# Self-attention inside a two-layer transformer kernel: weighing two units behind, the causal cut on GpSimd, fewer accumulated probabilities, folded reciprocals, loads issued by ScalarE

### What is the reference?

```python
scale = HD ** (-0.5)
scores = jnp.einsum('bhqd,bhkd->bhqk', q, k) * scale
mask = jnp.tril(jnp.ones((sq, sk), bool))
scores = jnp.where(mask, scores, -jnp.inf)
w = jax.nn.softmax(scores, axis=-1)
out = jnp.einsum('bhqk,bhkd->bhqd', w, v)
```

### Which lines change?

- TensorE weighs unit g-2 instead of g-1, after the second score of unit g, and the items of a unit are spread 1/4, 0, 1/4, 1/2 over its four scores instead of evenly.
- The mask matmul onto the scores of a diagonal unit is gone. GpSimd sets the upper triangle of `pt` to zero with one select per diagonal unit, and the weighing waits for it.
- Of the off-diagonal units of a chunk GpSimd adds up 2 of 4, 5 of 8 and 7 of 12 instead of 4 of 4, 8 of 8 and 10 of 12. The others get a set of ones matmuls of their own.
- The denominators are folded by DMA into 128x16, inverted in one short instruction, written to DRAM and spread back by DMA. The last chunk is inverted whole.
- The loads of queries, keys and values after the first group are issued by ScalarE instead of SyncE. `wait` became `wait_ge` in places where the value is always positive. `SC` is 2, the constant that stood there before.

```diff
-    PT, QR, MP, AR, SR = 6, 4, 2, 2, 3
...
+    PT, QR, MP, SC, AR, SR = 6, 4, 2, 2, 2, 3
...
+    SUMMED = {1: (1, 1, 0, 0), 2: (2, 2, 1, 0), 3: (2, 2, 2, 1)}
...
     def summed_of(q):
-        return [k for k in order_of(q) if not is_diagonal(q, k)][:10]
+        off = [k for k in order_of(q) if not is_diagonal(q, k)]
+        return [k for i, k in enumerate(off) if i % q < SUMMED[q][i // q]]
...
         width = (CH - start_of(q, k)) / CH
-        return 900 * width + 960 * width + (200 + 960 * width if is_diagonal(q, k) else 100)
+        return 950 * width + 1200 * width + (860 * width if k not in summed_of(q) else 0)
...
+    left_at = {first_unit[wq] + 2: n for n, wq in enumerate(CHUNKS[1:])}
+    cut_number = {g: n for n, g in enumerate(g for g, (w, q, k) in enumerate(UNITS) if is_diagonal(q, k))}
...
 
     def parts(g):
         todo = STEPS[g]
-        return [todo[len(todo) * h // HG:len(todo) * (h + 1) // HG] for h in range(HG)]
+        cuts = [0] + [len(todo) * share // 4 for share in (1, 1, 2, 4)]
+        return [todo[cuts[h]:cuts[h + 1]] for h in range(HG)]
...
+        dens = st.sb("dens", [P, 2, CH // DH])
...
-        sc = st.psum("sc", [P, 2, BANK])
+        sc = st.psum("sc", [P, SC, BANK])
...
+        def load_q(eng, n):
+            w, q = CHUNKS[n]
+            toks = slice((w // G) * S + q * CH, (w // G) * S + q * CH + CH)
+            for part, kind in Q_PARTS:
+                eng.dma_start(raw32(qs[part * DH:part * DH + DH, n % QR]),
+                              heads(kind, w, toks)).then_inc(q_loaded[n % QR], 16)
...
+                def fold_den(n):
+                    sp.wait_ge(den_left, n + 1)
+                    for h in range(HG):
+                        sp.dma_start(dens[h * DH:h * DH + DH, n % 2, :],
+                                     total[h * DH:h * DH + 1, n % 2, :].rearrange("o (r c) -> o r c", r=DH)
+                                     ).then_inc(dens_loaded[n % 2], 16)
+
+                def unfold_den(n):
+                    sp.wait_ge(inverse_done, n + 1)
+                    sp.dma_start(inverse_rows[n % 2:n % 2 + 1, :].rearrange("o (p c) -> (o p) c", p=P),
+                                 dens[:, n % 2, :]).then_inc(rows_back[n % 2], 16)
+
+                def spread_den(n):
+                    sp.wait_ge(rows_back[n % 2], (n // 2 + 1) * 16)
+                    for h in range(HG):
+                        sp.dma_start(total[h * DH:h * DH + DH, n % 2, :],
+                                     inverse_rows[n % 2:n % 2 + 1, h * CH:h * CH + CH].to_broadcast([DH, CH])
+                                     ).then_inc(inverse_spread[n % 2], 16)
...
                     if q == 0:
-                        load_v(0)
+                        load_v(sp, 0)
                 put_row(0)
                 row_chunks = {row_at[wq]: n for n, wq in enumerate(CHUNKS)}
-                for g, (w, q, k) in enumerate(UNITS):
-                    n = chunk_of(w, q)
-                    at = g - first_unit[w, q]
-                    if at == 1 and n >= 1 and n + QR - 1 < len(CHUNKS):
-                        wait(sp, scored, first_unit[w, q] * HG)
-                        load_q(n + QR - 1)
-                    if at == 2 and q == 0 and w + 1 < NW:
...
+                for g in range(len(UNITS)):
                     for i in STEPS[g]:
                         if i in row_chunks:
                             put_row(row_chunks[i])
-                    if at == 3 and n >= 1:
-                        store(n - 1)
+                    if g in left_at:
+                        fold_den(left_at[g])
+                    if g - 3 in left_at:
+                        unfold_den(left_at[g - 3])
+                    if g - 4 in left_at:
+                        spread_den(left_at[g - 4])
+                    if g - 6 in left_at:
+                        store(left_at[g - 6])
...
+                def cut_unit(g):
+                    w, q, k = UNITS[g]
+                    block_ = pt[:, g % PT, :, start_of(q, k):start_of(q, k) + P]
+                    pool.wait_ge(exp_done, g * HG + HG)
+                    pool.affine_select(out=block_, in_=block_, compare_op=ALU.is_ge, fill=0.0, base=0,
+                                       pattern=[[0, HG], [1, P]], channel_multiplier=-1).then_inc(cut, 1)
...
                 def leave(n):
-                    wait(pool, inverse_done, (n + 1) * TT)
+                    if n == len(CHUNKS) - 1:
+                        pool.wait_ge(inverse_done, n + 1)
+                    else:
+                        pool.wait_ge(inverse_spread[n % 2], (n // 2 + 1) * HG * 16)
                     pool.tensor_tensor(att[:, n % 2, :], att[:, n % 2, :], total[:, n % 2, :],
                                        ALU.mult).then_inc(att_done, 1)
...
+                    if is_diagonal(q, k):
+                        cut_unit(g)
+                    if g - 5 in left_at:
+                        leave(left_at[g - 5])
...
+                def invert(n):
+                    dve.wait_ge(dens_loaded[n % 2], (n // 2 + 1) * HG * 16)
+                    dve.reciprocal(dens[:, n % 2, :], dens[:, n % 2, :]).then_inc(inverse_done, 1)
...
+                for g in range(len(UNITS)):
+                    for lot in parts(g):
                         for i in lot:
                             read(i)
-                        if at in (1, 2) and part % 2 and n >= 1:
-                            invert(n - 1, (at - 1) * 2 + part // 2)
-                for t in range(TT):
-                    invert(len(CHUNKS) - 1, t)
+                    if g - 2 in left_at:
+                        invert(left_at[g - 2])
+                n = len(CHUNKS) - 1
+                dve.wait_ge(den_left, n + 1)
+                dve.reciprocal(total[:, n % 2, :], total[:, n % 2, :]).then_inc(inverse_done, 1)
 
             @block.scalar
             def _(act):
@@ -1516,18 +1546,19 @@
...
                     for h in range(HG):
                         exp(g, h)
-                        if n >= 1 and at == 1 and h == 0:
-                            leave_out(n - 1)
-                        if n >= 1 and at == 1 and h == 1:
-                            leave_den(n - 1)
+                        if g + 1 in left_at and h == 2:
+                            leave_out(left_at[g + 1])
+                        if g + 1 in left_at and h == 3:
+                            leave_den(left_at[g + 1])
+                    if at == 1 and n >= 1 and n + QR - 1 < len(CHUNKS):
+                        load_q(act, n + QR - 1)
+                    if at == 3 and q == 0 and w + 1 < NW:
+                        wait(act, unit_done, first_unit[w, 0])
+                        load_k(act, w + 1)
+                        load_v(act, w + 1)
...
-                    diagonal = is_diagonal(q, k)
-                    last = pe.matmul(sc[:, h % 2, start:CH], ks[0:STACK + 1, u, h, k * P:k * P + P],
-                                     qs[0:STACK + 1, n % QR, h, start:CH], start=True, stop=not diagonal)
-                    if diagonal:
-                        last = pe.matmul(sc[:, h % 2, start:start + P], c["ident_bf"][:, :], mask_k[:, :],
-                                         start=False, stop=True)
-                    last.then_inc(scored, 1)
+                        pe.wait_ge(row_loaded[n % 2], (n // 2 + 1) * 16)
+                    wait(pe, exp_done, g * HG + h + 1 - SC)
+                    pe.matmul(sc[:, (g * HG + h) % SC, start:CH], ks[0:STACK + 1, u, h, k * P:k * P + P],
+                              qs[0:STACK + 1, n % QR, h, start:CH], start=True, stop=True).then_inc(scored, 1)
...
+                    pe.wait_ge(exp_done, g * HG + HG)
+                    if g in cut_number:
+                        pe.wait_ge(cut, cut_number[g] + 1)
...
                     if k not in summed_of(q):
-                        opens = k == q * TT
+                        opens = (w, q) not in opened
+                        opened.add((w, q))
...
-                        if h == 1 and g > 0:
-                            weigh(g - 1)
-                weigh(len(UNITS) - 1)
+                        if h == 1 and g >= 2:
+                            weigh(g - 2)
+                for g in range(len(UNITS) - 2, len(UNITS)):
+                    weigh(g)
```

More of the change, by code:

```diff
@@ L1314, in stage_self @@
         ones = st.sb("ones", [P, DH])
-        mask32 = st.sb("mask32", [P, P])
-        mask_k = st.sb("mask_k", [P, P], BF16)
         mask_row = st.sb("mask_row", [P, WIDE])
@@ L1327, in stage_self @@
         den = st.psum("den", [P, BANK])
+        inverse_rows = nc.dram_tensor(f"{tag}_inverse_rows", (2, HG * CH), F32, kind="Internal").ap()
         const_made = st.sem("const_made")
@@ L1339, in stage_self @@
         exp_done = st.sem("exp_done")
+        cut = st.sem("cut")
         added = st.sem("added")
@@ L1344, in stage_self @@
         den_left = st.sem("den_left")
+        dens_loaded = [st.sem(f"dens_loaded{i}") for i in range(2)]
```

(85 more changed lines are left out.)

### Where does the old version spend its time?

How to read it: one execution, slowest core, us unless ns; L and a number is a source line. 1 busy time by engine, 2 the same in 40 slices (tenths; PEclk the granted TensorE clock), 3 DMA queues, 4 the chain that set the end, 5 groups by cost and what they waited for, 6 DMA issues and landing times. The chain is left out here.

```text
span 4095.2 us, 51716 instructions
## 1 busy us (share of the span) xinstructions
PE 3682.0 (90%) x18912; PEld 2589.1 (63%) x18912; DVE 2078.6 (51%) x3615; ACT 1389.2 (34%) x2464; POOL 1443.5 (35%) x748
## 2 busy tenths in 40 slices
PE   7984699999979979999999999968799679999999
PEld 6763588888858844444444444426577467888887
DVE  6876233333322257667667766615588453333222
ACT  4541311111122214555555555552255323111111
POOL 3434410000011104575576566566244445000000
PEclk9996899999989979999999999988899889999999
DMA  2218421111135553303312312016411453100000
GB/s 79 75 49 290 128 80 42 52 42 42 42 110 191 182 147 70 69 18 81 73 29 68 70 43 54 16 37 234 145 52 54 168 205 118 62 31 31 31 31 21
DMA packets 186168, 344.21 MB, mean 84 GB/s; under 512 B 13936, under 2 KB 31856, under 8 KB 183280
## 3 DMA queue, kind: packets, MB, share of 16 engines
q1 hardware_dynamic: 159472, 291.19, 23.5%
q10 hardware_dynamic: 26496, 50.34, 3.3%
HBM read 198.60 MB, written 142.61 MB: 83 GB/s over the span
## 5 line engine op out<-in xcount | busy, mean ns | idle before, releaser
L1520 ACT ACTIVATE sa_pt<-sa_sc 128x512 f32<-128x512 f32 (+3 forms) x1280 | 632.9, 532 | 599.7 <-PE sa_sc L1580 314.8
L1446 POOL TENSOR_TENSOR sa_acc<-sa_acc,sa_pt 128x1024 f32<-128x1024 f32 x256 | 601.6, 2375 | 65.7 <-ACT sa_pt L1520 64.6
L440 DVE CAST ff_h_hi<-ff_act_out 128x512 fp32r<-128x512 f32 x256 | 144.9, 566 | 932.2 <-ACT ff_act_out L423 932.1
L423 ACT ACTIVATE ff_act_out<-ff_up,vector_columns 128x512 f32<-128x512 f32 x256 | 176.5, 689 | 1118.1 <-PE ff_up L79 1117.9
L1580 PE MATMUL sa_sc<-sa_qs,sa_ks 97*128 97x512 f32 (+3 forms) x1280 | 515.1, 437 | 37.0 <-ACT sa_pt L1520 19.6
L1580 PEld LDWEIGHTS sa_sc<-sa_qs,sa_ks 97*128 97x128 f32 x1280 | 231.3, 190 | 427.8 <-ACT sa_pt L1520 285.9
L1566 PE MATMUL sa_mp<-sa_ks,sa_qs 96*128 96x512 f32 (+3 forms) x1280 | 420.4, 396 | 41.2 <-DVE sa_part_max L1479 17.9
L77 PE MATMUL ff_up<-ff_x_hi,ff_w_hi 128*128 128x512 f32 x1024 | 402.0, 393 | 40.1 <-POOL ff_w_lo L299 33.3
L77 PE MATMUL ff_acc<-ff_w_hi,ff_h_hi 128*128 128x512 f32 x1024 | 402.0, 393 | 0.0
L79 PE MATMUL ff_up<-ff_x_hi,ff_w_lo 128*128 128x512 f32 x1024 | 402.0, 393 | 0.0
L78 PE MATMUL ff_acc<-ff_w_lo,ff_h_hi 128*128 128x512 f32 x1024 | 401.4, 392 | 0.0
(11 more groups left out here) (168 smaller groups left out, 6342.5 us busy)
## 6 DMA issues: line engine op xcount, KB each, us to landing
sa_qs<-qk SPq DMA_DIRECT2D x96, 256.0 KB, 5.0
sa_ks<-qk SPq DMA_DIRECT2D x21, 1024.0 KB, 13.6
att_t<-ca_att SPq DMA_DIRECT2D x64, 256.0 KB, 2.0
ff_x_raw<-norm_t SPq DMA_DIRECT2D x64, 256.0 KB, 5.8
ff_w_raw<-in_L_w SPq DMA_DIRECT2D x64, 256.0 KB, 2.7
qk<-qkv_hi SPq DMA_DIRECT2D x16, 1024.0 KB, 4.2
qk<-qkv_lo SPq DMA_DIRECT2D x16, 1024.0 KB, 6.5
pr_x_raw<-att_t SPq DMA_DIRECT2D x64, 256.0 KB, 3.2
```

What stands on the lines that cost most here:

```text
L423: act.activation(act_out[:, j % 2, :], up[:, j % 2, :], ACT.Gelu, bias=b1[:, j:j + 1]).then_inc(gelu_done, 1)
L440: dve.tensor_copy(h_hi[:, j % 4, :], act_out[:, j % 2, :]).then_inc(hi_done, 1)
L1446: pool.tensor_tensor(acc[:, slot, hs, :], before, pt[:, g % PT, hs, :], ALU.add).then_inc(added, 1)
L1520: act.activation(pt[:, g % PT, h, start:CH], sc[:, h % 2, start:CH], ACT.Exp, scale=SCALE).then_inc(exp_done, 1)
```

### How fast was the old version?

| | before |
|---|---|
| time, median of 3 runs | 4090.47 us (4088.46 to 4091.07) |
| the profiled execution: time, span | 4097.1 us, 4095.2 us |
| PE busy | 3682.0 us (90%) |
| DVE busy | 2078.6 us (51%) |
| ACT busy | 1389.2 us (34%) |
| POOL busy | 1443.5 us (35%) |

### Faster or slower?

Change in run time: +2.2%.

The changed kernel took 4179.87 us (median of 4 runs, 4173.83 to 4183.17) against 4089.47 us before. The ratio is 1.0221 with a 95% interval of 1.0203 to 1.0239: 90 us slower. The loss lies in the self-attention stage: its first score came at the same time (1515.1 us, before 1514.4 us) and its last one 85 us later (2822.9 us, before 2737.7 us). The rest of the kernel is unchanged.

The account below looks back on a forecast made before the run. The prediction took TensorE to bound the self-attention stage. It summed 60 us added matmuls - 35 us masks - 80 us waits = -55 us, with loads giving back perhaps 10, to 4045 us, range 3965 to 4120 us.

Parts of the forecast that it names:

- loads issued by ScalarE giving back perhaps 10: Self-attention stage: later loads issued by ScalarE cost perhaps 10 us, ahead of an exponential 28 times.
- The prediction's own way to a slower kernel: Self-attention: hidden gaps are throughput, only 60 us of ones matmuls arrive, VectorE waits; about 4125 us; slower overall: chance 0.26.
- 64 more sets of ones matmuls: TensorE in self-attention: added sets at about 0.97 us each cost about 60 us.
- 512 masks fewer: TensorE in self-attention: removed mask matmuls, estimated at 0.05 to 0.1 us each, save about 35 us.
- The balance of +25 us: TensorE in self-attention: 60 us for added ones matmuls against 35 us for removed mask matmuls.
- GpSimd's slack: Self-attention: GpSimd gives up 128 additions of 2375 ns, but has slack, so this buys nothing directly.
- Removed waits: Self-attention: later weighing, hidden exponentials and shorter reciprocals give back 0.25 us a unit, 80 us in all.
- The reciprocals: VectorE in self-attention: 942 ns each, shrinking to almost nothing, so items wait less; part of the 80 us.

### Why was the prediction wrong?

The forecast was 4045 us, 45 us faster; measured were 4179.87 us, 90 us slower. The main cause of the slowdown is that ScalarE, which makes the exponentials on the critical path, was given the query loads, and seven times one of them was issued 5 to 8 us behind ScalarE's own 3 MB of key loads and 1 MB value load, most of it still in flight. The instruction took up to 11.96 us, ScalarE stood still for 75.1 us in all, and TensorE with it. Issuing just that one load in four five units later, on the same engine, took the kernel from 4179.87 us to 4093.84 us. Moving the loads alone into the kernel before made it 68 us slower.

- The prediction had "loads issued by ScalarE giving back perhaps 10" us. This is the step that failed, by 76 us. It took the issuing time of SyncE as the price (1.91 us for three query loads), and put 28 such times, 53 us in all, at 10 without a reason. The price was neither: it was one instruction that ended only 0.4 to 0.5 us before the last of the key loads ahead of it had landed. The trace before shows this on SyncE. One query instruction, issued at 1543.98 us, 3.4 us behind SyncE's own key and value loads, took 11.89 us, and a store at 1710.39 us, 15 us behind such loads, took 3.39 us, where the next one took 0.37 us. SyncE could afford that. The Trainium skill, page "DMA: Bandwidth & Descriptors", section "Issuing engines are not separate DMA queues", says that the time an issuing engine spends on a DMA "is usually small relative to the DMA itself". By the measured 453 ns against 4.7 us to landing the trace agrees for most of the 84 query instructions, and with seven it does not: they took 8.5 us to 12 us.
- The clock was not in the sum. ScalarE's gaps are 75.1 us, the loss undone by the later load is 86 us. The granted clock was 0.50 to 0.63 in the first stretches behind the gap; that this makes up the rest of 11 us is argued from those rows, not shown by a run of its own.
- The prediction's own way to a slower kernel ended at 4125 us, 55 us short, and had VectorE wait for folded denominators while the key loads fill the DMA engines. VectorE did wait for them (31.0 us in 7 waits with the query loads on SyncE), but TensorE waited no longer for VectorE's reads there (52.9 us) than with the later load on ScalarE (53.2 us). The engine whose wait reached TensorE was GpSimd, which multiplies by them: with the query loads on SyncE GpSimd stood still for 11.3 to 11.5 us at six of the new groups, and what stands behind that multiplication in its program came late.
- 64 more sets of ones matmuls were to cost 60 us and 512 masks fewer to give 35 us back. The balance of +25 us was not found, nor was it refuted. With masks and additions put back together (query loads on SyncE) the ratio to before went from 1.0048 to 1.0030, with overlapping intervals; but that variant had 16.8 us of waits for GpSimd's sums and a slightly lower clock (0.98 against 0.99 from 1600 to 2600 us), which may hide the balance. With the additions alone put back the kernel grew 19 us slower, since the weighing then waited 51.2 us for GpSimd's select instead of 7.3 us. 37 us of that are six waits in which GpSimd first stood still for the denominators and then had two additions to do before the select. That GpSimd's slack makes fewer additions worthless was wrong: being busy 29% of the span says how much it works, not how soon it answers.
- Removed waits were to give 80 us. That was right in direction, and too large as a net gain. Undoing the new order cost 52 us, and there 23.6 us of visible waits were for the select that the change itself brought, 20 us of them behind the denominators. Against the kernel before, the new order with folding, old masks and old sums gained nothing (ratio 1.0030). TensorE's visible waits for ScalarE's emptying of the output bank (7.5 us) did vanish. But items bunched behind the last two scores wait for VectorE, whose reads of them take 0.8 to 1.2 us on average by kind: 19.5 us of waits before (17.9 and 1.6), 53.4 us in the changed kernel (35.3 and 18.1), and 19.2 us (12.1 and 7.1) with the items spread evenly again and the weighing one unit behind.
- The reciprocals shrank as foreseen, from 942 ns each, four per chunk, to 246 ns, one per chunk. VectorE became less busy, yet TensorE waited longer for it. The price of the folding, GpSimd's wait for the way through DRAM and back, was not in the sum. What this part is worth alone was not run.

So without the blocked load the whole change comes to +0.1% (interval +0.01% to +0.20%) where -55 us was forecast. In that kernel TensorE has no visible wait for the select. Its visible waits up to 2660 us are 68.8 us, 53.2 us of them for VectorE's reads, against 39.1 us before. So what the new order gained lies in the gaps that the overlapping records hide, and how it divides among order, folding, sets and masks stays open.

The kernel with the query loads on SyncE was 0.4% slower than the one with the later load on ScalarE. The traces show a chain for it that no run isolates: GpSimd waited up to 11.5 us at a time for the denominators (81.3 us in all) where in the other it waited up to 8.8 us (69.0 us in all), TensorE then waited 7.3 us for the select (none in the other), and behind such a wait the granted clock fell, to 0.50 from 1896 to 1900 us; from 1600 to 2600 us it was 0.99 against 1.00.

### What carries over to other kernels?

Before a DMA issue is moved to a computing engine, look in the trace for what stands ahead of it in that engine's queue, not at its median issue time: behind 4 MB in flight the next issue held the engine until the third of four loads had all but landed. Put such loads on an engine that nothing waits for, or leave the distance in time that the loads ahead need to land. Look for such long issues in the trace before, on the engine that could afford them. And when work moves off the bottleneck engine to an idle one, count what stands ahead of it there in program order, and what that waits for: a busy share of 29% hid additions of 2.4 us and waits of up to 11 us for a DMA.

### What was not expected of the hardware?

- One DMA issue instruction held ScalarE for 8.5 to 12 us (84 query instructions: 317 ns, median 453 ns, 11958 ns) when issued 5 to 8 us behind three key loads and a value load of 1 MB each on the same queue. It ended 0.4 to 0.5 us before the third of them landed, with the fourth still in flight. SyncE was held for 11.89 us in the same way. Three issued on the other queue 4.6 us behind the same loads took 1.38 us, and three on the same queue 24 us behind took 1.31 us.
- With the DMA engines' share at 1.03 to 1.06, TensorE was busy for 4.67 and 4.31 us of 5 us at the full clock, while GpSimd waited 8.3 us for 64 KB DMAs that spread the denominators.
- GpSimd's select over four 128x128 blocks at once, 128x512 elements, took 635 ns, against 1280 ns for its multiplication of 128x512 elements.
